# The second norm's modulation moved to per-channel form, the attention's gate multiplied into the output weights, three x buffers

**Profiler page.** How to read it: one execution, slowest core, us unless ns; L and a number is a source line. 1 busy time by engine, 2 the same in 40 slices (tenths; PEclk the granted TensorE clock), 3 DMA queues, 4 the chain that set the end, 5 groups by cost and what they waited for, 6 DMA issues and landing times.

```text
span 1123.9 us, 15975 instructions; the slowest of 8 cores (1107.1 to 1123.9 us)
## 1 busy us (share of the span) xinstructions
PE 902.3 (80%) x5152; PEld 431.0 (38%) x5152; DVE 546.6 (49%) x804; ACT 286.8 (26%) x420; POOL 218.2 (19%) x183
## 2 busy tenths in 40 slices
PE   4535588889999978999467645799799989999993
PEld 1112244454545333444234323354344444444441
DVE  1557858802222566785888657752123222222221
ACT  3111224432356223434200112212112222212220
POOL 0100000000000100000000200133455545554542
PEclk9778689999999989999678866899899999999997
DMA  9997723169360899656953585355789988988986
GB/s 269 207 228 161 161 74 102 69 115 148 41 118 2 136 222 226 203 162 168 184 152 103 138 229 177 57 103 108 135 169 164 170 156 164 170 165 155 160 171 107
DMA packets 59292, 167.15 MB, mean 149 GB/s; under 512 B 7744, under 2 KB 7744, under 8 KB 59216
## 3 DMA queue, kind: packets, MB, share of 16 engines
q0 software_dynamic: 35552, 95.01, 50.0%
q1 hardware_dynamic: 23664, 71.11, 19.8%
HBM read 132.11 MB, written 67.65 MB: 178 GB/s over the span
## 4 chain that ended last, share of the span: by engine, by line
DMA 40%; PE 29%; DVE 15%; issue 9%; ACT 3%; SPq 2%; DVEq 1%; POOL 0%; POOLq 0%; ACTq 0%
DMA out<-ysb,idx 27%; PE psC L483 5%; DMA h2scr<-h2b 4%; DMA xo<-x 3%; PE psA L547 2%; DVE xo L875 2%; PE psA L416 2%; PE psC L547 2%; PE psB L547 2%; DVE t L872 2%; DMA xb<-x 2%; DMA WM<-wmod 2%; DVE ffst L878 2%; DVE lnst L795 2%; PE psA L565 2%
## 5 line engine op out<-in xcount | busy, mean ns | idle before, releaser
L1279 POOL DMA_INDIRECT out<-ysb,idx x78 | 122.1, 1566 | 227.2 <-DMA out<-ysb,idx 138.5
L660 PE MATMUL psA<-EXP,hgT 128*128 x624 | 145.6, 388 | 2.2 <-ACT hgT L1245 1.6
L660 PE MATMUL psB<-EXP,hgT 128*128 x624 | 144.7, 386 | 0.8 <-issue 0.5
L1064 DVE SCALAR_TENSOR_TENSOR ysb<-psB,wsl,gb 128x1024 f32<-128x1024 f32 x39 | 50.0, 1283 | 141.1 <-PE psB L665 115.9
L1064 DVE SCALAR_TENSOR_TENSOR ysb<-psA,wsl,gb 128x1024 f32<-128x1024 f32 x39 | 50.0, 1283 | 131.0 <-PE psA L665 129.2
L579 PE MATMUL psT<-id,h2b 128*128 128x128 bf16 x256 | 24.2, 250 | 82.1 <-ACT h2T L1197 75.8
L660 PEld LDWEIGHTS psA<-EXP,hgT 128*128 128x128 bf16 x624 | 61.0, 100 | 71.0 <-issue 9.6
L660 PEld LDWEIGHTS psB<-EXP,hgT 128*128 128x128 bf16 x624 | 60.4, 99 | 69.0 <-issue 6.5
L1265 POOL DMA_INDIRECT hg<-h2scr,idx x78 | 77.1, 988 | 21.3 <-issue 19.7
L1245 ACT ACTIVATE hgT<-psT 128x1024 bf16<-128x1024 bf16 x39 | 39.9, 1024 | 158.8 <-PE psT L640 158.8
L1245 ACT ACTIVATE hgT<-psC 128x1024 bf16<-128x1024 bf16 x39 | 39.9, 1024 | 154.8 <-PE psC L640 147.4
(11 more groups left out here) (208 smaller groups left out, 1265.7 us busy)
## 6 DMA issues: line engine op xcount, KB each, us to landing
xb<-x SPq DMA_DIRECT2D x32, 512.0 KB, 4.3
xo<-x SPq DMA_DIRECT2D x32, 512.0 KB, 5.0
out<-xo SPq DMA_DIRECT2D x32, 512.0 KB, 3.9
EXP<-expw POOLq DMA_DIRECT2D x7, 2048.0 KB, 40.5
WM<-wmod SPq DMA_DIRECT2D x16, 512.0 KB, 18.0
h2scr<-h2b SPq DMA_DIRECT2D x32, 256.0 KB, 4.9
WMB<-wmod POOLq DMA_DIRECT2D x2, 2048.0 KB, 26.4
WM<-wmod POOLq DMA_DIRECT2D x2, 2048.0 KB, 21.6
```

Of the source, the lines that this page charges most:

```text
L660: t.matmul(halves(y)[h], hgT[i % 3][:, k, :], pieces[w][0], start=(k == 0), stop=False)
L1064: v.scalar_tensor_tensor(ysb[i % NYS], psAB[i % 2], wsl[n][:, j:j + 1], gb2[n], ALU.mult, ALU.mult).then_inc(v_y, 1)
L1279: g.indirect_dma_start(dout[n], bass.IndirectOffsetOnAxis(idx[n][:, j:j + 1], 0), ysb[i % NYS], None, compute_op=ALU.add).then_inc(d_y[n], 16)
```

**Old kernel.**

| what | us |
|---|---|
| median of 3 runs (1117.44 to 1119.51) | 1118.36 |
| the profiled execution's own time | 1125.49 |
| its span, slowest core (all eight: 1107.1 to 1123.9) | 1123.9 |
| PE busy | 902.3 (80%) |
| DVE busy | 546.6 (49%) |
| ACT busy | 286.8 (26%) |
| normed tiles h2b written, first and last start | 383.8 and 697.7 |
| TensorE on one tile of the first half: WO, bias row, values, turn | 3.47 + 0.53 + 3.56 + 0.45 |
| gate multiply on VectorE (L872), one tile | 1.22 |
| table products of the routing (L607), both sequences, 128 in the window 560 to 780 | 21.2 |
| first step of the long run of output transfers in the chain of waits | 717.86 |

**Reference program.**

```python
mod = (silu(c) @ wmod)                       # sa, ca, ga, sb, cb, gb: one row of 1024 each
ga = sign(ga) * max(|ga|, 0.25)              # likewise gb
h = layernorm(x) * (1 + ca) + sa
x = x + ga * attn(h)                         # attention between the 16 heads; energies summed over tokens
h = layernorm(x) * (1 + cb) + sb
x = x + gb * ffn(h)                          # gate (1024 x 8), top 2 of 8 experts (1024 x 1024), weighted sum
# attn: q, k, v = h @ Wq, h @ Wk, h @ Wv; out = softmax(sum q k / 8) over heads, times v; out @ Wo + bo
# ffn:  p = softmax(max(h @ gate_W + gate_b, 1e-4)); w = max(p, 0.1) normed over the two chosen; y / 2
```

**Modification.**

- The gate of the attention no longer multiplies each tile. `gate_weights` multiplies WO, and the bias row, by the gate row once for each sequence, on VectorE; the second copy of WO takes the place of expert 2's weights, so expert 2 is loaded when tile 15's product is done.
- The norm of the second stage writes only (x - mean) / std, as one ScalarE operation (`normed`). Its scale and shift come later: (1 + cb) is multiplied into the gate's weights, the shift's part of the scores is added to the gate's bias, and for the experts ScalarE's copy of the turned tile applies both by channel, in eight operations in place of one.
- The rows cb and sb are computed as columns (channels on partitions), with 64 narrow products each in place of 16 wide ones.
- There are three x buffers in the output stage throughout; before there were four up to tile 25 and two after. The space of the old third and fourth held the second half of expert 0, which is now loaded at once.

```diff
-X1 = 9
+X1 = 5
 MID = 8
 RT_D, RT_M, RT_WT, RT_POS, RT_E, RT_OH, RT = 4, 10, 31, 37, 42, 42, 77
-XO_LATE = 26
-XO = [i % (4 if i < XO_LATE else 2) for i in range(NU)]
-XON = [XO[:i + 1].count(b) for i, b in enumerate(XO)]
+NXO = 3
+XO = [i % NXO for i in range(NU)]
+XON = [i // NXO + 1 for i in range(NU)]
...
+    WOG = [at("WOG0", [128, NCHUNK, HID], BF16, 2 * W16), WO]
     G = at("G", [128, NCHUNK, HID], BF16, WO_AT)
     RE = WO_AT + W16
-    xo = ([at(f"xo{i}", [128, HID], F32, RE + 4096 * i) for i in range(2)]
-          + [at(f"xo{i}", [128, HID], F32, 8192 + 4096 * (i - 2)) for i in (2, 3)])
-    t2 = at("t2", [128, HID], F32, RE + 8192)
+    xo = [at(f"xo{i}", [128, HID], F32, RE + 4096 * i) for i in range(NXO)]
...
+            if j in (3, 4):
+                for c in range(NCHUNK):
+                    for k in range(NCHUNK):
+                        m = t.matmul(psC[:, 2 * c:2 * c + 2], W[:, k, 128 * c:128 * c + 128],
+                                     csil[:, k, :], start=(k == 0), stop=(k == NCHUNK - 1))
+                m.then_inc(t_row, 1)
+                return
...
+        def gate_shift():
+            t.wait_ge(d_cst2, 4 * 16)
+            t.wait_ge(v_row, 2)
+            for n in range(N_SEQ):
+                for k in range(NCHUNK):
+                    m = t.matmul(psC[:, 512 + 8 * n:520 + 8 * n],
+                                 shiftb[:, k, n:n + 1].to_broadcast([128, 128]),
+                                 gatew[:, k, :], start=(k == 0), stop=(k == NCHUNK - 1))
+            m.then_inc(t_gm, 1)
...
-            if i == 0:
-                t.wait_ge(d_wo, 16)
-                t.wait_ge(d_cst2, 4 * 16)
+            if a == 0:
+                t.wait_ge(v_ga, 9 * (n + 1))
             if i < 2:
                 t.wait_ge(s_v, NT)
             else:
                 t.wait_ge(v_x1, X1 * (i - 2) + 1)
             for m8 in range(NCHUNK):
                 for h in range(2):
-                    t.matmul(halves(ps)[h], SCR[:, a, m8, :], WO[:, m8, 512 * h:512 * h + 512],
+                    t.matmul(halves(ps)[h], SCR[:, a, m8, :], WOG[n][:, m8, 512 * h:512 * h + 512],
                              start=(m8 == 0), stop=False)
             for h in range(2):
-                m = t.matmul(halves(ps)[h], onesb[0:1, :], halves(borow)[h],
...
-                m = t.matmul(psL[n][:, 8 * u:8 * u + 8], h2T[:, k, :], gatew[:, k, :],
+                m = t.matmul(psL[n][:, 8 * u:8 * u + 8], h2T[:, k, :], gatem[n][:, k, :],
...
-                v.tensor_copy(mrowb, ps).then_inc(v_row, 1)
+                v.tensor_copy(shift, cols).then_inc(v_col, 1)
+                v.tensor_copy(shiftb, cols).then_inc(v_row, 1)
             elif j == 4:
-                v.tensor_scalar_add(mrowb, ps, 1.0).then_inc(v_row, 1)
+                v.tensor_scalar_add(scale, cols, 1.0).then_inc(v_row, 1)
...
+        def gates():
+            v.wait_ge(d_cst2, 4 * 16)
+            v.wait_ge(v_row, 3)
+            for n in range(N_SEQ):
+                v.tensor_tensor(gatem[n], gatew,
+                                scale[:, :, n:n + 1].to_broadcast([128, NCHUNK, NEXP]),
+                                ALU.mult).then_inc(v_gm, 1)
+            v.wait_ge(t_gm, 1)
+            for n in range(N_SEQ):
+                v.tensor_tensor(gbm[n], psC[:, 512 + 8 * n:520 + 8 * n], gbrep,
+                                ALU.add).then_inc(v_gm, 1)
...
+        def gate_weights(n):
+            b = 9 * n
+            if n == 0:
+                v.wait_ge(d_wo, 16)
+                v.wait_ge(d_cst2, 4 * 16)
+                v.wait_ge(t_fd, 16)
+            else:
+                v.wait_ge(v_ga, b)
+            v.wait_ge(d_rep[n], 16)
+            for m8 in range(NCHUNK):
+                v.tensor_tensor(WOG[n][:, m8, :], WO[:, m8, :], garep[n],
+                                ALU.mult).then_inc(v_ga, 1)
+            v.tensor_tensor(bog[n], borow, garep[n][0:1, :], ALU.mult).then_inc(v_ga, 1)
         def out_tile(i):
             n = i // NT
             b = X1 * i
             x, c = xo[XO[i]], ffst[i % 2]
             v.wait_ge(t_o, i + 1)
-            if i % NT == 0:
-                for j in range(3):
-                    v.wait_ge(d_rep[j], 16 * (n + 1))
-            if i == 0:
-                v.wait_ge(t_sel, 2)
-            else:
-                v.wait_ge(v_x1, b)
-            v.tensor_mul(t2, psAB[i % 2], garep).then_inc(v_x1, 1)
+            v.wait_ge(d_xo[XO[i]], 16 * XON[i])
+            v.tensor_add(x, x, psAB[i % 2]).then_inc(v_x1, 1)
+            if i:
+                out_factors(i - 1)
             v.wait_ge(v_x1, b + 1)
-            v.wait_ge(d_xo[XO[i]], 16 * XON[i])
-            v.tensor_add(x, x, t2).then_inc(v_x1, 1)
-            v.wait_ge(v_x1, b + 2)
+            if i >= 2:
+                v.wait_ge(s_h2, i - 1)
             for h in range(2):
                 v.bn_stats(c[:, 6 * h:6 * h + 6], halves(x)[h]).then_inc(v_x1, 1)
+            v.wait_ge(v_x1, b + 3)
+            v.bn_aggr(c[:, 12:14], c[:, 0:12]).then_inc(v_x1, 1)
             v.wait_ge(v_x1, b + 4)
-            v.bn_aggr(c[:, 12:14], c[:, 0:12]).then_inc(v_x1, 1)
-            v.wait_ge(v_x1, b + 5)
             v.tensor_scalar_add(c[:, 13:14], c[:, 13:14], EPS_LN).then_inc(v_x1, 1)
-            v.scalar_tensor_tensor(t2, x, c[:, 12:13], cb1rep,
-                                   ALU.subtract, ALU.mult).then_inc(v_x1, 1)
+        def out_factors(i):
+            c = ffst[i % 2]
             v.wait_ge(s_x1, i + 1)
-            v.reciprocal(c[:, 15:16], c[:, 14:15]).then_inc(v_x1, 1)
-            v.wait_ge(v_x1, b + 8)
-            if i >= 2:
-                v.wait_ge(t_T2, i - 1)
-                v.wait_ge(d_h2w[i % 2], 16 * (i // 2))
-            v.scalar_tensor_tensor(h2b[i % 2], t2, c[:, 15:16], sbrep,
-                                   ALU.mult, ALU.add).then_inc(v_x1, 1)
+            v.reciprocal(c[:, 15:16], c[:, 14:15]).then_inc(v_nm, 1)
+            v.wait_ge(v_nm, 2 * i + 1)
+            v.tensor_scalar(c[:, 13:14], c[:, 12:13], c[:, 15:16], -1.0,
+                            ALU.mult, ALU.mult).then_inc(v_nm, 1)
...
+        def normed(i):
+            c = ffst[i % 2]
+            s.wait_ge(v_nm, 2 * (i + 1))
+            if i >= 2:
+                s.wait_ge(t_T2, i - 1)
+                s.wait_ge(d_h2w[i % 2], 16 * (i // 2))
+            s.activation(h2b[i % 2], xo[XO[i]], AF.Identity, bias=c[:, 13:14],
+                         scale=c[:, 15:16]).then_inc(s_h2, 1)
...
-            s.activation(hgT[i % 3].rearrange("p k t -> p (k t)"), psH[i % 2],
-                         AF.Copy).then_inc(s_ht, 1)
+            n, _ = ORDER[i]
+            if i == 0:
+                s.wait_ge(v_row, 3)
+            for k in range(NCHUNK):
+                m = s.activation(hgT[i % 3][:, k, :], psH[i % 2][:, 128 * k:128 * k + 128],
+                                 AF.Identity, bias=shift[:, k, n:n + 1], scale=scale[:, k, n:n + 1])
+            m.then_inc(s_ht, 1)
...
-        load_expert(0, slice(0, 4))
+        load_expert(0)
         g.wait_ge(t_v, NT)
         load_expert(4)
         load_expert(5)
         load_expert(3)
-        g.wait_ge(t_fd, 16)
-        load_expert(2)
         g.wait_ge(t_v, NU)
         load_expert(1)
         load_expert(6)
+        g.wait_ge(t_o, NT)
+        load_expert(2)
         g.wait_ge(v_rt, RT)
         load_expert(7)
-        g.wait_ge(v_x1, X1 * (XO_LATE - 1) + 7)
-        for k in (2, 3):
-            g.wait_ge(d_x1w[k], 16 * XO.count(k))
-        load_expert(0, slice(4, NCHUNK))
         for i in range(AHEAD):
...
-            if XON[i] > 1:
-                y.wait_ge(v_x1, X1 * max(k for k in range(i) if XO[k] == b) + 7)
+            if i >= NXO:
+                y.wait_ge(s_h2, i - NXO + 1)
                 y.wait_ge(d_x1w[b], 16 * (XON[i] - 1))
-            elif b >= 2:
-                y.wait_ge(t_t, 4 * NCHUNK)
             elif i == 0:
                 y.wait_ge(v_ln, LN * NU)
+            elif i == 2:
+                y.wait_ge(v_row, 4)
...
+            if i and i + 2 < NU:
+                out_load(i + 2)
+            if i:
...
```

More of the change, by code:

```diff
@@ L165, in build_program @@
     tsb = [at(f"tsb{i}", [128, 512], BF16, RE + 18432 + 1024 * i) for i in range(2)]
-    esb = at("esb", [128, 128], F32, RE + 20480)
-    nid = at("nid", [128, HID], BF16, RE + 22528)
+    esb = at("esb", [128, 128], F32, RE + 22528)
+    att = at("att", [16, 128], BF16, RE + 23040)
+    e16 = at("e16", [16, 64], F32, RE + 23296)
+    nid = at("nid", [128, HID], BF16, RE + 20480)
     zero = at("zero", [128, HID], F32, SC + 16384)
@@ L179, in place_at @@
         return a
-    garep = place_at("garep", [128, HID], BF16)
-    cb1rep = place_at("cb1rep", [128, HID], BF16)
-    sbrep = place_at("sbrep", [128, HID], BF16)
+    garep = [place_at(f"garep{n}", [128, HID], BF16) for n in range(N_SEQ)]
+    spare = place_at("spare", [128, HID], BF16)
     borow = place_at("borow", [1, HID], BF16)
+    bog = [at("bog0", [1, HID], BF16, RE + 22528), borow]
```

(99 more changed lines are left out.)

**Forecast.** The prediction took TensorE to pace the first 16 output tiles and VectorE the last 16, whose relief saves 45 us after transfers. With 8 us for gate products and 2 for buffers: 1118 - 45 + 8 + 2 = 1083 us, range 1055 to 1108.

**Effect.** The edit saved 3.5% of the run time.

The kernel took 1079.59 us in the median of 4 runs (1078.77 to 1080.71), where the kernel before took 1117.90 us (1116.78 to 1119.51, 4 runs): a ratio of 0.9653, 95% interval 0.9639 to 0.9667. The forecast was 1083 us. In the profiled execution all eight cores took 1070.2 to 1078.4 us. The profiled execution of before (1125.49 us) lay 7.6 us over its median, so differences between the two traces add up to a few us more than the 38.3 us of the medians. In which stretch those 7.6 us lie is not known. The kernel before was measured again beside the experiments: with the first four, on one chip, it took 1120.64 us (1117.05 to 1133.44), with the last two, on another, 1127.14 us (1122.73 to 1131.55).

The account below looks back on a forecast made before the run.

Parts of the forecast that it names:

- the expert stage only moved earlier: Expert stage behind the output tiles: its some 407 us were to start earlier and otherwise stay the same.
- VectorE sets the pace in the last 16 tiles, and without 3.8 us a tile 180 us fall to 115: Last 16 output tiles: VectorE paces; 61 us less work brings the half from 180 us near 115, close to TensorE.
- The routing was put at some 55 us of VectorE: Last 16 output tiles: routing of the first sequence was to take VectorE some 55 us in all, besides 3.5 a tile.
- The 21 us of table products: Last 16 output tiles: TensorE's table products were to add 21 us to its about 5 us a tile.
- The transfers take 20 us back, with three x buffers and not four: Last 16 output tiles: full transfer engines, expert 2's load and fewer x buffers give back 20 us, leaving 45 us saved.
- The late load of expert 2: Last 16 output tiles: expert 2's load now falls there, one reason for the 20 us given back to transfers.
- Eight us for the gate products before tile 0: Before tile 0: sixteen products, at most 1.2 us each, 20 us of VectorE, half hidden under value products; 8 us counted.
- In the first 16 tiles TensorE sets the pace, and that stays: First 16 output tiles: TensorE paces with 3.47 + 0.53 + 3.56 + 0.45 us a tile, unaltered by the change.
- Three buffers cost 2 us in the first half: First 16 output tiles: three x buffers under the expert loads may cost 2 us.
- The two rows as columns cost nothing: The two rows made as columns: 128 narrow products at 6.0 us, about what the wide ones cost, so nothing added.
- The eight copies for each expert tile stay hidden: Expert stage: ScalarE's eight smaller copies for each tile stay hidden, as its idle time there is large.
- The way to slower: Last 16 output tiles: each waits for a 13.4 us load, 214 us for 180, kernel near 1160 us; slower 0.07.

Follow-up runs that it names:

- the first four: Changed kernel with: three VectorE operations a tile from 16 (1095.01 us); old x buffers (1102.48); no gate products, expert 2 early (1084.12); the latter two together (1105.96).
- the last two: Changed kernel with two x buffers from tile 26, expert 0 early (1105.27 us); changed kernel with expert 0's second half late, three x buffers (1094.20 us).

**Why the prediction was right, and which of its steps were wrong.**

The prediction gave 1083 us and the kernel took 1079.59 us, from 1117.90. The direction, the size and the place (the output stage, with the expert stage only moved earlier) were right. The way to the sum was not, and that the sum came out is luck. It had 45 us off in the last half of the output tiles and 10 us added before and in the first half; the traces have 28 off in the last half and 16 off before it. All tile times here are of the start of VectorE's addition of x, one in each of the 32 output tiles, in the mean of the eight cores.

**The main cause.** The last output tile began 43.9 us earlier, through three things in the main. VectorE had less to do in each tile: alone, that gave 18.0 us by tile 25, the reload of the rows included. The rows of the second sequence no longer had to be reloaded. And the last six tiles had a third x buffer, with expert 0 out of their way. The last six tiles gave the largest part, 59.9 us before and 40.7 after, and there the relief of VectorE alone costs time: with all transfers placed as before (and the attention's gate left out) these six took 64.5 us and the kernel 1105.96 us, ratio 0.9854. With the whole change but two x buffers in the last six tiles these took 62.5 us and the kernel 1105.27 us, ratio 0.9811. With both it was 1079.59 us, ratio 0.9653. The other way round is milder: with VectorE's work put back from tile 16 on and the three buffers and expert 0's early load kept, the last six tiles took 47.3 us and the kernel 1095.01 us, ratio 0.9747.

**"VectorE sets the pace in the last 16 tiles, and without 3.8 us a tile 180 us fall to 115": the first half right for most tiles, the second wrong.** The forecast was 65 us from that, or 45 with 20 taken back by the transfers. Tiles 15 to 31 went from 178.9 to 150.8 us, 28 us less, and with the relief alone to 174.8, 4 us less. VectorE did pace most tiles of the kernel before: in tiles 15 to 25 it waited only 5.0 us for TensorE, and 7.2 for the reloaded rows. What the prediction missed is what stands right below it. It took TensorE's own work, 5 us a tile and 21 us of table products, as the next limit. The next limit was a loop through VectorE, ScalarE and TensorE of 11 to 12 us in three of the routing tiles, in both kernels, and VectorE's waits for TensorE's products rose to 46.8 us. Tiles 15 to 25 lost 8.9 us only, and 6.5 of these were no arithmetic: the three modulation rows of the second sequence, reloaded at tile 16, had held VectorE up until they landed, a wait that the prediction did not list although it stood in the chain. Putting three operations of 1.28 us back in each tile from 16 on, 61.6 us of work, cost 11.4 us there. Two terms of the step were too large as well. The routing was put at some 55 us of VectorE, and the trace of before has about 31 us in that half. The 21 us of table products are those of both sequences; the half has the 64 products of the first, 12.6 us. With both put right, its bound would have been lower still, near 93 us (16 tiles of 5 us and 12.6, an estimate).

**"The transfers take 20 us back, with three x buffers and not four": wrong in sign.** The prediction compared three with four, but the last six tiles had had two. With two, the load of tile i + 1 can only start when tile i - 1's norm has read its x, so load, addition, statistics and norm stand in one row, 9.2 us a tile. With the old buffers and the late half of expert 0 put back, the last six tiles took 64.1 us for 40.7 and the kernel 1102.48 us, ratio 0.9825. The third buffer alone is worth 21.8 us of that stretch, expert 0's early second half alone 7.4. The late load of expert 2, named as the danger, cost nothing: with the gate products left out, tiles 15 to 25 take 110.3 us with it early, and in after 110.1 with it late.

**"Eight us for the gate products before tile 0": mis-sized, it was nothing.** The 18 products (two are of the bias row) took 0.67 to 0.69 us each, 11.2 us from first to last, for a bound of 1.2 each, and ended 0.6 us before TensorE's first output product began, which had waited for a copy of ScalarE: without them tile 0 came at 371.0 us for 370.9. The Trainium skill, "VectorE: DVE Perf Modes", section "The perf-mode tier table", says that an operation on two tensors runs at twice the rate when they are bf16 in SBUF, and at the plain rate in fp32 or with an operand in PSUM. The trace comes near it: 1024 elements took 0.686 us from bf16 in SBUF and 1.22 us in fp32, 1.8 times.

**"In the first 16 tiles TensorE sets the pace, and that stays": wrong, they gained 11.0 us, and the start 4.8.** Before, VectorE needed 7.9 us for tile 0 and 7.3 for tile 1, where TensorE can give a tile each 4.1 us. Under the expert loads VectorE then stood still itself for the store of the normed tile:

```profile
DVE h2b L891 <- DMA h2scr<-h2b: 20.6, 6, 6.7
```

That is 20.6 us in six waits on one core. From tile 8 to 15 it ran at its own 7.5 us or a little more a tile, still behind TensorE. After, the norm and the wait for the store are ScalarE's, and from tile 9 on TensorE's 8.2 us a tile are the pace, as the prediction said. Of the 11.0 us the relief gives 9.3 (121.3 us with it alone) and the late load of expert 2 some 3; three buffers in place of four take some 1.5 back. Of the 4.8 at the start, 1.8 is that the addition no longer follows a gate multiply, 2.0 that TensorE's first output product begins earlier, and the rest that this product took longer on five of the eight cores before; no run shows what moved these two.

**"Three buffers cost 2 us in the first half": right.** With four it was 118.1 us, with three 119.6, a difference that is near the scatter of such stretches (some 1 us).

**"The two rows as columns cost nothing": better than that.** 64 narrow products took 1.74 us, in after:

```profile
252.37 1.74 PE L405 MATMUL psC<-csil,WMB 128*128 128x2 bf16 x64 [2.21 <-ACT G L1203]
```

where 16 wide ones had taken 5.15 us for the first of these rows and 3.61 for the second:

```profile
299.14 3.61 PE L391 MATMUL psC<-WM,csil 128*2 128x512 bf16 x16
```

**"The eight copies for each expert tile stay hidden": right.** ScalarE took 2.9 us for them in place of 1.02, its busy time in the expert stage rose from 81 to 228 us, and the stage kept its length within some 3 us.

**The way to slower** had each tile wait 13.4 us for its load. Such loads came (14.04 us from issue to landing in one tile of the last six), but with a third buffer a load overlaps the tiles around it: VectorE's longest wait for x there was 6.5 us on the slowest core.

What stays open: the x buffers were not changed in a kernel with VectorE's old order of work. In the last six tiles of the kernel before VectorE waited 15.6 us for x and otherwise ran at its own 7.5 us a tile, so a third buffer alone can give at most those 15.6 us there (an estimate from that trace). The kernel with VectorE's operations put back from tile 16 on fits: it takes 47.3 us for the last six tiles, 12.6 less than before, with its norm on ScalarE.

**What to carry to other kernels.**

An engine that sets the pace gives back only what lies between it and the next chain: follow one iteration through all its engines first. Here VectorE hardly waited in the routing tiles, and a loop over three engines stood right below it, so that 61.6 us of its work were worth 11.4. Putting the work back and reading which waits it fills shows this directly. Count the buffers where the stage ends and not only where it begins, and ask which operation reads a buffer last. When that reader moves to a later place on another engine, the same two buffers cost more (64.5 us for 59.9), and one more buffer can be worth more than the arithmetic that was saved. Look in the chain for single waits at the seam between two phases, as the 6.5 us of the reloaded rows here, because a change that makes the reload needless takes them away whole.

**What the runs showed of the hardware that was not expected.**

- ScalarE's 128x128 copies with scale and bias by channel show 465 ns each, but eight of them fill 2.90 us, so a new one starts each 0.35 us. The instructions of ScalarE in after, in order of time:

```profile
801.07 2.90 ACT L1322 ACTIVATE hgT<-psC,shift,scale 128x128 bf16<-128x128 bf16 x8 [1.64 <-PE psC L672]
```

- A product by one bias row costs as much time on VectorE as one by 128 rows: in the gate products 1x1024 took 0.67 us (673 ns) beside 0.69 us (686 ns) for 128x1024, both in bf16.
